# Cross-attention and experts in one kernel: mixing weights multiplied into wv first, and ctx-wo split around it

### What does this kernel compute?

```python
def reference(x, ctx_1024, ...):                   # 4 batches of 512 x 256, fp32
    xn = layernorm(x)
    Q, K, V = xn @ wq, ctx @ wk, ctx @ wv          # 16 heads of 16 channels
    corr = irfft(rfft(Q) * conj(rfft(K)), n=512)   # along the 512 positions
    top_vals, top_idx = top_k(corr, 6)
    w = softmax(top_vals)
    out = sum_i w[i] * V rolled by top_idx[i] over the 16 channels of each head
    x = x + out @ wo
    xh = layernorm(x)
    logits = xh @ wr + br                          # 4 experts, the best 2 per token
    gates = softmax(top 2 of logits)
    y = gelu(xh @ w1[e] + b1[e]) @ w2[e] + b2[e]
    return x + sum over the chosen e of gate * (y[e] - c[e] + c_sum)   # c[e], c_sum: of b1, w2, b2 alone
```

### What was edited?

The transposed `mix` of a batch is multiplied into wv first (four multiplications of 128 columns), and that product into ctx-wo (four of 512). wv comes transposed from the host. ctx-wo of the second half of the channels is done in two parts, around the new small product, and the logits of the batch before stand between the first half and the transposes of `mix`. Statistics and norm of x of batch 2 move ahead of the loop, those of batch 3 into step 0, and the loads of x go with them. The load of ctx still waits for the last ctx-wo multiplication of its buffer.

```diff
@@ sync
             load_residual(1)
+            load_x(2)
             sp.wait_ge(s_blank, 2)
...
+            load_x(3)
             for b in range(B - 1):
                 if b + 2 < B:
-                    load_x(b + 2)
                     load_ctx(b + 2)
@@ gpsimd
             cross_spectrum(0)
+            rsqrt(2, mv, vare, rstd, nmr, s_mv, s_rstd, s_xn)
             for b in range(B):
                 if b + 1 < B:
                     cross_spectrum(b + 1)
                 if b + 2 < B:
-                    rsqrt(b + 2, mv, vare, rstd, nmr, s_mv, s_rstd, s_xn)
+                    if b == 0:
+                        rsqrt(3, mv, vare, rstd, nmr, s_mv, s_rstd, s_xn)
@@ scalar
-            def copy_ctx_wo(b):
-                for c in range(DC):
-                    act.wait_ge(s_cwo, 2 * b + c + 1)
-                    if b:
-                        act.wait_ge(s_vwo, 2 * b)
-                    nc_act(cwo[:, c, :, :], ps[:, INV + c, :], ACT.Copy).then_inc(s_cwoc, 1)
-
-            def copy_value_wo(b, cs_):
-                for c in cs_:
-                    act.wait_ge(s_vwo, 2 * b + c + 1)
-                    if b:
-                        act.wait_ge(s_att, b)
-                    nc_act(vwo[:, c, :, :], ps[:, ATT + c, :], ACT.Copy).then_inc(s_vwoc, 1)
+            def copy_ctx_wo(b, c):
+                act.wait_ge(s_cwo, 2 * b + c + 1)
+                if b:
+                    act.wait_ge(s_att, b)
+                nc_act(cwo[:, c, :, :], ps[:, INV + c, :], ACT.Copy).then_inc(s_cwoc, 1)
 
             def copy_mix(b):
                 act.wait_ge(s_mt, b + 1)
-                nc_act(mixt[:, :, :], ps[:, INV, 0:D], ACT.Copy).then_inc(s_mtc, 1)
+                if b:
+                    act.wait_ge(s_wm, b)
+                nc_act(mixt[:, :, :], ps[:, ATT, 0:D], ACT.Copy).then_inc(s_mtc, 1)
+
+            def copy_mixed_wv(b):
+                act.wait_ge(s_wm, b + 1)
+                if b:
+                    act.wait_ge(s_att, b)
+                nc_act(wm[:, :, :, :], ps[:, ATT + 1, :], ACT.Copy).then_inc(s_wmc, 1)
+
+            def copies_to_attend(b):
+                copy_ctx_wo(b, 0)
+                copy_mix(b)
+                copy_mixed_wv(b)
+                copy_ctx_wo(b, 1)
...
             evens_copy(0)
+            norm_x(2)
             exp_top(0)
...
                 if b < B - 1:
-                    copy_ctx_wo(b)
+                    copies_to_attend(b)
                 split_w2(4 * b + 1)
-                copy_value_wo(b, (0,))
-                copy_mix(b)
-                copy_value_wo(b, (1,))
-                if b + 2 < B:
-                    norm_x(b + 2)
+                if b == 0:
+                    norm_x(3)
@@ vector
             products(0)
+            stats_x(2)
...
-                if b + 2 < B:
-                    stats_x(b + 2)
+                if b == 0:
+                    stats_x(3)
@@ tensor
-            def ctx_wo(b):
+            def ctx_wo(b, c, halves=range(2)):
 
                 pe.wait_ge(s_corr, 2 * b + 2)
-                for c in range(DC):
-                    for half in range(2):
-                        for k in range(2):
-                            last = mm(ps[:, INV + c, half * D:(half + 1) * D],
-                                      cs[:, b % 2, 2 * half + k, c * P:(c + 1) * P], wo_s[:, k, :],
-                                      start=(k == 0), stop=(k == 1))
+                for half in halves:
+                    for k in range(2):
+                        last = mm(ps[:, INV + c, half * D:(half + 1) * D],
+                                  cs[:, b % 2, 2 * half + k, c * P:(c + 1) * P], wo_s[:, k, :],
+                                  start=(k == 0), stop=(k == 1))
+                if half == 1:
                     last.then_inc(s_cwo, 1)
 
-            def value_wo(b):
+            def transpose_mix(b):
 
                 if b + 1 < B:
                     pe.wait_ge(s_prod, 2 * b + 4)
+                pe.wait_ge(s_mix, b + 1)
+                for k in range(DC):
+                    last = nc.tensor.transpose(ps[:, ATT, k * P:(k + 1) * P], mix[:, k, :], ident)
+                last.then_inc(s_mt, 1)
+
+            def mixed_wv(b):
+
+                pe.wait_ge(s_mtc, b + 1)
+                for d in range(DC):
+                    for c in range(DC):
+                        last = mm(ps[:, ATT + 1, (d * DC + c) * P:(d * DC + c + 1) * P], wv_s[:, c, d * P:(d + 1) * P],
+                                  mixt[:, c, :], start=True, stop=True)
+                last.then_inc(s_wm, 1)
+
+            def attend(b, d):
+
+                pe.wait_ge(s_wmc, b + 1)
+                pe.wait_ge(s_cwoc, 2 * b + d + 1)
...
+                    last = mm(ps[:, ATT + c, :], wm[:, d, c, :], cwo[:, d, :, :].rearrange("p a n -> p (a n)"),
+                              start=(d == 0), stop=(d == DC - 1))
...
-                ctx_wo(b)
+                ctx_wo(b, 0)
                 if b:
                     logits(b - 1)
-                value_wo(b)
+                transpose_mix(b)
+                ctx_wo(b, 1, (0,))
+                mixed_wv(b)
+                ctx_wo(b, 1, (1,))
+                attend(b, 0)
                 if b:
                     prefix(b - 1)
-                attend(b)
+                attend(b, 1)
```

More of the change, by code:

```diff
@@ L152, in xattn_ffn_kernel @@
         cwo = place("ctx_wo", [P, DC, 2, D])
-        vwo = place("value_wo", [P, DC, 2, D])
+        wm = place("mixed_wv", [P, DC, DC, P])
+        at[0] += DC * D * 4
         b1rows = place("b1rows", [E * HC, P])
@@ L230, in xattn_ffn_kernel @@
             ("inverse_ready", "even_copied", "corr_ready", "neg_max_ready", "exp6_ready", "mix_ready")]
-        s_cwo, s_cwoc, s_vwo, s_vwoc, s_mt, s_mtc, s_att, s_x1 = [sem(n) for n in
-            ("ctx_wo_ready", "ctx_wo_copied", "value_wo_ready", "value_wo_copied", "mix_transposed", "mix_t_copied",
+        s_cwo, s_cwoc, s_wm, s_wmc, s_mt, s_mtc, s_att, s_x1 = [sem(n) for n in
+            ("ctx_wo_ready", "ctx_wo_copied", "mixed_wv_ready", "mixed_wv_copied", "mix_transposed", "mix_t_copied",
              "att_ready", "x1_ready")]
@@ L1216, in inverse @@
                 if b:
-                    pe.wait_ge(s_mtc, b)
+                    pe.wait_ge(s_cwoc, 2 * b)
                 for c in cs_:
@@ new lines, in transpose_mix @@
+                last.then_inc(s_mt, 1)
[9 more added lines that the diff above has]
+                pe.wait_ge(s_cwoc, 2 * b + d + 1)
+                for c in range(DC):
+                    last = mm(ps[:, ATT + c, :], wm[:, d, c, :], cwo[:, d, :, :].rearrange("p a n -> p (a n)"),
+                              start=(d == 0), stop=(d == DC - 1))
+                if d == DC - 1:
+                    last.then_inc(s_att, 1)
@@ L1302, in unmoved @@
                 else:
-                    pe.wait_ge(s_mtc, B)
+                    pe.wait_ge(s_cwoc, 2 * B)
                 dst = ps[:, CB[e // 2], (e % 2) * D:(e % 2 + 1) * D]
@@ L1491 @@
         laid[name] = _np.asarray(inputs[name]).reshape(D, HP, DC, DH).transpose(0, 2, 3, 1).reshape(D, D)
+    laid["L0_xattn_wv"] = laid["L0_xattn_wv"].T
     feeds = [(n, _np.ascontiguousarray(laid[n])) for n in _INS] + [("constants", constant_table(_np))]
```

### What did one profiled run look like?

The page is one execution under the profiler, slowest core; times in us unless marked ns, Lnnn a source line. Parts: engine busy times, 40 slices in busy tenths (PEclk is TensorE's granted clock), DMA queues, the critical chain, the costliest instruction groups (busy, mean ns, idle before and its releaser), DMA issues.

```text
span 367.9 us, 8183 instructions
## 1 busy us (share of the span) xinstructions
PE 344.8 (94%) x2463; PEld 321.1 (87%) x2464; DVE 252.2 (69%) x657; ACT 217.7 (59%) x438; POOL 167.1 (45%) x216
## 2 busy tenths in 40 slices
PE   8899999999989999999989999999999999999660
PEld 7788688778779689999979999999999999999660
DVE  4565698779799878989965666656665665478530
ACT  1432666555426459999397667866686667856220
POOL 3490611746817147187555532454235523454331
PEclk9999999999999999999999999999999999999896
DMA  8962354345423553162353213331233113312200
GB/s 272 385 212 96 115 200 145 117 143 184 133 86 134 141 175 118 52 183 75 41 107 59 46 17 54 58 54 19 38 52 58 29 14 41 45 19 27 26 2 0
DMA packets 25819, 34.69 MB, mean 94 GB/s; under 512 B 2976, under 2 KB 22336, under 8 KB 25792
## 3 DMA queue, kind: packets, MB, share of 16 engines
q0 software_dynamic: 7664, 12.67, 17.0%
q1 hardware_dynamic: 13776, 17.48, 15.0%
q10 hardware_dynamic: 4352, 4.20, 4.0%
HBM read 22.17 MB, written 12.56 MB: 94 GB/s over the span
## 4 chain that ended last, share of the span: by engine, by line
PE 68%; DVE 10%; issue 6%; DMA 5%; POOL 4%; ACT 4%; DVEq 1%; SPq 1%; ACTq 0%; POOLq 0%
PE banks L1209 8%; PE banks L1399 7%; PE banks L1400 7%; PE banks L1401 7%; PE banks L1381 7%; PE banks L1382 7%; PE banks L1383 7%; PE banks L1184 3%; PE banks L1232 3%; PE banks L1378 2%; PE banks L1379 2%; ACT hidden L623 2%; PE banks L1357 2%; DVE w1lo L1004 1%; POOL rows_by_expert L418 1%
## 5 line engine op out<-in xcount | busy, mean ns | idle before, releaser
L1399 PE MATMUL banks<-w2hi,hidden_hi 128*128 x280 | 78.8, 282 | 1.5 <-DVE hidden_lo L991 1.2
L1400 PE MATMUL banks<-w2lo,hidden_hi 128*128 x280 | 79.1, 283 | 0.0
L1401 PE MATMUL banks<-w2hi,hidden_lo 128*128 x280 | 79.1, 282 | 0.0
L1381 PE MATMUL banks<-xhat_hi,w1hi 128*128 128x256 f32 x256 | 73.8, 288 | 1.5 <-DVE w1lo L1004 0.8
L991 DVE TENSOR_TENSOR hidden_lo<-hidden,hidden_hi 128x512 fp32r<-128x512 f32 (+1 forms) x76 | 48.3, 653 | 39.1 <-ACT hidden_hi L610 38.9
L1382 PE MATMUL banks<-xhat_lo,w1hi 128*128 128x256 f32 x256 | 72.4, 283 | 0.0
L1383 PE MATMUL banks<-xhat_hi,w1lo 128*128 128x256 f32 x256 | 72.4, 283 | 0.0
L455 POOL TENSOR_TENSOR y_gated<-y_shifted,gates_tile 128x256 f32<-128x256 f32 x35 | 32.4, 925 | 85.3 <-DVE y_shifted L1013 79.6
L464 POOL DMA_INDIRECT out<-y_gated,tokens_tile x35 | 56.6, 1616 | 16.3 <-issue 16.3
L623 ACT ACTIVATE hidden<-banks,b_tile 128x256 f32<-128x256 f32 x128 | 53.3, 467 | 17.2 <-PE banks L1383 10.5
L1399 PEld LDWEIGHTS banks<-w2hi,hidden_hi 128*128 128x128 f32 x280 | 53.2, 190 | 1.9 <-issue 1.9
(11 more groups left out here) (218 smaller groups left out, 650.1 us busy)
## 6 DMA issues: line engine op xcount, KB each, us to landing
rows_in<-rows_by_expert SPq DMA_DIRECT2D x16, 261.0 KB, 3.6
w1raw<-in_L_ffn_w POOLq DMA_DIRECT2D x4, 1024.0 KB, 6.2
w_stage<-in_L_ffn_w ACTq DMA_DIRECT2D x16, 256.0 KB, 2.8
x_ring<-in_x SPq DMA_DIRECT2D x4, 512.0 KB, 5.6
ctx_ring<-in_ctx SPq DMA_DIRECT2D x4, 512.0 KB, 4.7
residual_ring<-in_x SPq DMA_DIRECT2D x4, 512.0 KB, 7.3
out<-residual_ring SPq DMA_DIRECT2D x4, 512.0 KB, 2.6
rows_by_expert<-blank_row SPq DMA_DIRECT2D x6, 261.0 KB, 4.5
```

What stands on the lines that cost most here:

```text
L1381: mm(dst, w1hi[:, r, c, w], xhi[:, r, c, :], start=(c == 0), stop=False)
L1399: mm(dst, hh, whi, start=(h == 0), stop=False)
L1400: mm(dst, hh, wlo, start=False, stop=False)
L1401: last = mm(dst, hl, whi, start=False, stop=(h == HC - 1))
```

### What were the times without the change?

| | before |
|---|---|
| time, median of 3 | 369.79 us (369.58 to 369.82) |
| the profiled execution | 369.89 us, span 367.9 us |
| PE busy | 344.8 us (94%) |
| DVE busy | 252.2 us (69%) |
| ACT busy | 217.7 us (59%) |
| POOL busy | 167.1 us (45%) |
| PE busy in 70:80, 100:110 and 130:140 us | 9.44, 8.95 and 9.26 us |

### Did it help?

The kernel now needs 2.2% more time.

| | before | changed |
|---|---|---|
| time, median (4 runs each) | 369.75 us (369.58 to 369.82) | 377.6 us (375.96 to 380.87) |
| ratio of times | 1 | 1.0224, 95% interval 1.0151 to 1.0297 |
| the same on a second occasion | 369.98 us (18 runs) | 375.93 us (6 runs), 1.017 (1.0119 to 1.0221) |
| profiled execution, span | 367.9 us | 379.0 us |
| PE busy | 344.8 us (94%) | 349.6 us (92%) |

The change made the kernel slower by some 1.7 to 2.2%. Its times lie far apart, and they go with the clock: the longest run had the lowest clock. The profiled one is the longest.

The account below looks back on a forecast made before the run. TensorE was taken to set the pace until the expert tiles. About 3.3 us late after step 1, plus 1.3 after step 2, up to 0.9 back in step 3, about 1.0 kept: 370.8 us, range 369.0 to 373.0.

Parts of the forecast that it names:

- the late load of ctx: Next ctx load, behind the last ctx-wo multiplication, comes about 2.8 us later in step 1, about 1.5 in step 0.
- Step 0: Loop step ending with the transform of batch 2: ends about 1.2 us later, with 2 us of idle TensorE.
- Step 1: Loop step ending with the transform of batch 3: ends about 3.3 us later than before, 5 us of idle TensorE.
- Step 2: Loop step without such a load: keeps its 0.9 us, the 1.1 us choice wait goes, leaving plus 1.3.
- Step 3: Last loop step: gives back up to 0.9 us, but batch 1's scatter waits for attention, so about 1.0 is kept.
- The arithmetic: TensorE's attention products: 0.9 us less per batch, 3.6 in all.
- The moved norms: Earlier norms of x: no help ahead of the transforms, since ctx is the last input; no size given.

### Why was the prediction wrong?

It forecast 370.8 us (369.0 to 373.0); measured were 377.6 us, and 375.9 on a second occasion (370.0 the kernel before beside it). "Slower" was right, and the late load of ctx that it named is the main cause, but its sum was 5 to 7 us short. Two terms were missing: the last step of the loop, which it took for a gain, and TensorE's clock, which it didn't count at all.

**The main cause.** The load of the next ctx waits for the last ctx-wo multiplication of its buffer, and the new order puts the logits, the transposes and the small product ahead of that. TensorE then waits for the fold of that ctx, 1.3 us for batch 2 and 3.1 us for batch 3 (0.6 before), and in both profiles of the changed kernel it goes on at half clock (granted clock 0.50) behind the longer wait. With ctx for the folds loaded early to another place, and TensorE's work in the same order, the kernel took 371.3 us instead of 375.9.

The loop has a step for each of the four batches, 0 to 3; steps 0 and 1 end with the transform of the batch two ahead.

**Step 0: right.** The transform of batch 2 was to come about 1.2 us later; it came at 50.41 instead of 49.31 us. The idle time ahead of it was 1.3 us, not the 2 that were forecast.

**Step 1: right in its mechanism, short in its size.** The transform of batch 3 was to start 3.3 us later. It started at 82.73 us instead of 77.4, 5.3 later, of which 1.7 was a stretch at half clock ahead of it; in a second profile of the same kernel, without that stretch, it started at 80.94, 3.5 later. There the load of ctx began 4.8 us later (72.41 instead of 67.59), more than the forecast's 2.8 for this step and 1.2 for the one before; it took 4.3 us instead of 5.1 and the fold 4.0 instead of 4.4, so that the good agreement is in part luck. The idle time ahead of the transform was 3.1 and 2.9 us, not the 5 that were forecast.

**Step 2: right but for the clock.** The wait for the choice of experts (1.1 us) went. The step was to end 1.3 us later than before. VectorE added the attention of batch 2 at 105.77 in the kernel before. In the changed kernel with useless multiplications in two of TensorE's waits, so that the clock stayed up, it was at 107.59, 1.8 later; in the changed kernel itself at 109.15 and 113.05.

**Step 3: the step that failed.** The forecast had it give time back, up to 0.9 us. It took 1.1 us instead, without any loss of clock: in the kernel with the filled waits TensorE began this step's ctx-wo at 116.51 instead of 114.64 us, 1.9 later, and came to the transposes of the last batch's rows 3.0 later. These are the two lines, of the kernel before and of that one:

```profile
137.41 1.03 PE L1270 MATMUL banks<-constants,rows_ring 128*128 128x128 f32 x8
140.41 1.03 PE L1290 MATMUL banks<-constants,rows_ring 128*128 128x128 f32 x8
```

ScalarE's split of w1 for the first expert tile now comes behind the copies of the small product and of the second half of ctx-wo. This is ScalarE's timeline in the changed kernel:

```profile
128.12 0.60 ACT L562 ACTIVATE mixed_wv<-banks 128x512 f32<-128x512 f32 x1 [1.37 <-PE banks L1260]
128.98 0.60 ACT L550 ACTIVATE ctx_wo<-banks 128x512 f32<-128x512 f32 x1 [0.27 <-PE banks L1240]
130.18 1.06 ACT L601 ACTIVATE w1hi<-w1raw 128x1024 fp32r x1 [0.60 <-issue]
...
132.19 0.61 ACT L523 ACTIVATE w2hi<-w_stage 128x512 fp32r<-128x512 f32 x1
```

and in the kernel before, where the split stood behind the copies of ctx-wo but ahead of the other copies for attention:

```profile
118.30 0.60 ACT L547 ACTIVATE ctx_wo<-banks 128x512 f32<-128x512 f32 x1 [0.54 <-PE banks L1232]
120.52 1.06 ACT L591 ACTIVATE w1hi<-w1raw 128x1024 fp32r x1 [1.62 <-DVE scratch_row L917]
...
122.53 0.61 ACT L519 ACTIVATE w2hi<-w_stage 128x512 fp32r<-128x512 f32 x1
```

The split is 9.7 us later, while TensorE reached this step's ctx-wo only 7.1 us later (121.77 instead of 114.64). VectorE takes up the w2 split, the w1 split, the add of attention and the split of the tile's rows in this order, and all of them slipped; TensorE waited 2.5 us for the last. With this split put earlier as well as the ctx, that wait went and the kernel took 369.9 us, which can't be told from the kernel before (ratio 1.0007, 0.9966 to 1.0047). The 1.4 us less than with ctx alone (371.3 us) are within the intervals.

**The clock: the other missing term, about half of the slowdown.** The forecast counted each wait by its length. But the span times one less the mean granted clock was 9.4 us in the changed kernel (11.7 on the first occasion) and 5.4 in the kernel before beside it. These 4.0 us more aren't all time: among the changed kernel's runs a microsecond more of them went with 0.8 us more of span, which makes some 3 us of the 6 an estimate for the clock. The runs at equal clock agree. The changed kernel's one run at 0.986 had a span of 371.3 us, 3.4 more than the kernel before at that clock (367.9, 29 runs): that is new waits less saved work. All its runs on that occasion had 374.3 in the mean, 6.5 more. Useless multiplications in two of the waits, which shortened none of them, brought the kernel from 375.9 to 373.0 us and the lost clock back to 5.3. The Trainium skill, page "TensorE: Matmul & The Clock Gate", section "HAM oscillation — how this bites in real kernels", says that waits for data between bursts of matrix products let the clock be throttled, so that the next burst starts slow. The trace agrees behind the 3.1 us wait (granted clock 0.50 from 84 to 86 us), and the kernel before with a fold made longer, which had a 3.4 us wait and full clock behind it in its profile, shows that it isn't so each time.

**The arithmetic: right.** 3.6 us less work of TensorE were forecast; the profile gives 3.0, by the busy time and the clock, and two profiles at clock 0.991 give 4.2: TensorE was busy for 339.9 us in the changed kernel with ctx and the w1 split early, and for 344.1 in the kernel before with a longer fold. The moved norms were said to help nothing; alone in the kernel before they gave 369.1 us (ratio 0.998, 0.996 to 1.0), so they aren't what made it slower.

**What stays open.** What decides in which run and at which place the clock falls. TensorE's waits of 1.9 us and more number nine in the profiles where nothing filled them. Half clock stands behind five, of 1.9, 2.5, 2.6, 2.9 and 3.1 us, and not behind four, of 2.0, 2.3, 2.3 and 3.4 us. It fell behind the logits at 70 and 104 us in one profile of the changed kernel and at 122 us in the other, with waits of at most 0.4 us ahead. With the logits behind the whole of ctx-wo it fell at none of these in the one profile, and the lost clock was 5.5 us, but the waits had grown and the kernel still took 373.5 us. In the kernel with ctx and the w1 split early the lost clock stayed at 7.7 us in the mean of its runs; its longest waits were 2.0, 1.5 and 1.1 us, in a profile without half clock behind them.

### What carries over to other kernels?

When an order of work is changed on the engine that sets the pace, list for each instruction that moves what its semaphore releases: here the last multiplication on a buffer also started a 4 us load and a 4 us fold, and a copy moved on ScalarE pushed back a split that the next phase began with. Count a wait of two microseconds or more on TensorE as its length and up to 1.7 us more for the clock behind it, which came in about half of the cases here, and widen the range where such waits come in, since the runs then differ. Cheap multiplications in a wait that can't be avoided held the clock up here, and they separate the two costs in an experiment. Where runs differ in clock, compare those of equal clock before calling anything a gain.

### What did the runs show of the hardware?

- A stretch at half clock (1.2 GHz) took away about 1.7 us of full clock each time that it was seen between matrix products. The mean clocks of the runs gather near 0.991, 0.987, 0.983, 0.979 and 0.975, some 0.004 apart, and one such stretch makes 0.0046 (1.7 of 370 us). That the steps between runs are single stretches is inferred, as most runs have no profile.
- Not all of it is time: over the runs of one kernel, a microsecond more of lost clock went with 0.5 to 0.9 us more of span.
- The kernel before isn't free of it: 29 of its 56 runs on the three later occasions had a clock of 0.986 or 0.987. Its profile, at 0.986, has a stretch of 0.83 from 340 to 350 us, where TensorE is busy for 7.14 of 10 us at the end.
- The logits (16 records with 4 columns moving, 1.95 us) with transposes behind them were followed by half clock with waits of no more than 0.4 us around them, in some runs, where ctx-wo ahead of them was halved: at 70, 104 and 122 us in the changed kernel's two profiles, at 120 us in that with ctx loaded early, which is four of nine places in these three profiles, and in none of nine in the three other profiles of this order. In the old order, with 3.5 us of ctx-wo ahead and 512-column products behind, the profile shows none.
